# Graph layers of a two-part GNN: one row tile in 64, and the last tile, fetched row by row from the sync engine

## The chip, the cores and the metric

The kernel runs on one core of a Trainium2 chip. The metric is device time in microseconds (us) of one execution. The engines are named as in the profile: PE (TensorE matmul), PEld (its weight load), DVE (VectorE), ACT (ScalarE), POOL (GpSimd) and SP (SyncE, which here only issues transfers). A "q" behind a name is the engine's sequencer: the part that waits, computes addresses and issues, while the engine itself stays idle.

## The reference, cut to what matters

A graph of N = 3125 nodes with D = 256 features and E = 53125 edges (self-loops among them), each with 128 attributes. First a graph-attention layer with residual and layer norm; then five layers (L = 5) of the following, with a batch norm over the nodes and a residual after each; then residual and layer norm.

```
deg = 1 + number of edges with row == node;  dinv = deg ** -0.5
norm = dinv[row] * dinv[col]
for l in range(5):
    xl  = h @ W[l] + b[l]
    ee  = edge_attr @ We[l] + be[l]
    msg = norm * relu(xl[row] + ee)
    agg = zeros.at[col].add(msg)
    conv = agg + relu(xl + root[l]) / deg
    h = batchnorm_relu(conv) + h
```

The change concerns `xl[row]`: for each edge, one row of 256 floats is fetched from a table of 3125 rows in device memory.

## The kernel before, in words

Everything ahead of the five layers (the attention layer, the softmax sums, the transposed edge attributes) is done in the first 1085 us and is not touched.

**Tiles.** Edges are sorted by destination and stand in tiles of 128. There are NT = 416 tiles per layer, numbered t = 16 k + c, with k from 0 to KT - 1 = 25 and slot c from 0 to NC - 1 = 15. The last tile (k = 25, c = 15) holds only TAIL = 5 real edges.

**The start of a layer.** PE and DVE make the table: 25 tiles of 128 rows of h @ W + b, which SP stores to device memory (`gcn0_table`, 257 floats per row, the last one being dinv, in layer 0; `gcn_table`, 256 floats, after that). POOL waits until all stores have landed (`rows_moved`).

**The loop over tiles.** For each of the 416 tiles:
- POOL issues one indirect gather (L1141): 128 table rows, chosen by a column of `src_idx`, into slot c of `xg`. Before tile n it waits on `c_sum` until tile n - 16, which used the same slot, has been added.
- SP loads transposed edge attributes for four tiles at a time (L1101, 256 KB, `attr_in`, four such groups c // 4). It waits on `c_ee` until PE has used the group's old contents, which are 16 tiles older.
- PE multiplies the attributes with We (`edge_term`, L1167, three tiles ahead of `sums`) into one of four banks `ps`.
- DVE (`add_rows`) builds the one-hot matrix S (L1278) and adds the gathered rows to the edge term: L1287 writes `ring_a` and signals `c_sum`. In layer 0 it first copies dinv of the gathered rows (L1284), for four tiles in one copy, and waits for all four gathers before it.
- ACT applies relu and dinv (L1211), PE multiplies with S (`sums`, L1176), DVE adds the result to the accumulator (L1304).
- Once per k there is a small extra step for the root term (L1185, L1311, L1317), and DVE loads 16 start columns into registers (`TENSOR_LOAD`, L203).

**Order.** It is written out by hand. POOL's program is 416 gathers in a row per layer, without a loop. PE, ACT and DVE run `pipelined` (L79), a loop whose body is one k, thus 16 tiles. SP runs `Fori(1, KT)` (L1111), whose body is the four loads of one k; then it issues the first four loads of the next layer.

**The end of a layer.** When the last tile has been added, DVE, ACT and POOL do the batch norm and PE starts on the next table. Between the last addition of one layer and the first gather of the next lie about 41 us.

Of the kernel before, what the change touches and what calls it, by code (L numbers as in the profile page):

```python
# [49 lines left out]
SLOTS = 13  # L50
CG = -(-KT // 4)
UG = -(-N // (4 * P))
S_RING = 8
RESET = -1e38
NO_EDGE = -1e30
# [32 lines left out]
def program(nc, x, src, dst, edge_attr, edge_weight, W_l, b_l, W_r, b_r, att, bias,  # L88
# [3 lines left out]
    with ctx:  # L92
# [5 lines left out]
        def sem(name):  # L98
            return ctx.enter_context(nc.semaphore(name))
# [98 lines left out]
        def reuse(n):  # L198
            return n + 1
# [37 lines left out]
        bat_T, bat_copy = ring_sem("bat_T", NG), ring_sem("bat_copy", 2)  # L237
        bat_out = [ring_sem(f"bat_out{i}", 16) for i in range(2)]

        bc_mm, bc_copy = sem("bc_mm"), sem("bc_copy")  # L240
        ln_rden, ln_den, ln_part, ln_z, ln_mean, ln_d, ln_sq, ln_var, ln_sd, ln_rs, ln_out = [
            ring_sem(n, 2) for n in ("ln_rden", "ln_den", "ln_part", "ln_z", "ln_mean", "ln_d", "ln_sq", "ln_var",
                                     "ln_sd", "ln_rs", "ln_out")]
# [843 lines left out]
        def rows_before(c):  # L1087

            return 16 * G * (KT // 2) if c < 2 * NG else 0

        def slot_stores(l, q):
            return 16 * (KT + l * -(-(TT - q) // SLOTS))

        with nc.Block() as block:
            @block.sync
            def _(sp):
                def load(l, k):
                    for g in range(NG):
                        n = (l * KT + k) * NG + g
                        sp.wait_ge(c_ee, G * n + G)  # L1100
                        sp.dma_start(attr_in[:, g, :, :].rearrange("p j e -> p (j e)"),  # L1101
                                     attr_T[ds((k) * NG + g, 1), :, :].rearrange("k p e -> (k p) e")
                                     ).then_inc(cat_in[g], 16)

                load(0, 0)
                for l in range(L):
                    for t in range(TT):
                        sp.wait_ge(t_row, of(l * TT + t))
                        table = gcn_table if l else gcn0_table
                        sp.dma_start(table[t * P:t * P + P, 0:D], t_rows[:, t % SLOTS, :]).then_inc(rows_moved[t % SLOTS], 16)  # L1110
                    with sp.Fori(1, KT) as k:  # L1111
                        load(l, k)
                    if l < L - 1:
                        load(l + 1, 0)

                for t in range(TT):
                    rows = min(P, N - t * P)
                    sp.wait_ge(f_row, t + 1)
                    sp.dma_start(out[t * P:t * P + rows, :], t_rows[0:rows, t % SLOTS, :]).then_inc(rows_moved[t % SLOTS], 16)
                for q in range(SLOTS):  # L1120
                    sp.wait_ge(rows_moved[q], slot_stores(L + 1, q))

            @block.gpsimd
            def _(pool):
                for l in range(L):
                    if l == 0:
                        nc.gpsimd.memset(acc[:], 0.0).then_inc(acc_zero, UG)
                    else:
                        for j in range(UG):
                            pool.wait_ge(bn_norm, (l - 1) * UG + j + 1)  # L1130
                            if j % 2:
                                h = hT[:, :, ucols(j)]
                                nc.gpsimd.tensor_tensor(h, h, hb[j % 3][:, :, 0:ulen(j)], ALU.add).then_inc(h_pool, 1)
                            nc.gpsimd.memset(acc[:, :, j * U:min(NP, j * U + U)], 0.0).then_inc(acc_zero, 1)
                    for q in range(SLOTS):
                        pool.wait_ge(rows_moved[q], slot_stores(l + 1, q))
                    for t in range(NT):
                        n, c = l * NT + t, t % NC
                        if n >= NC:
                            pool.wait_ge(c_sum, n - NC + 1 + RING)  # L1140
                        pool.indirect_dma_start(xgd[:, c, :] if l else xg[:, c, :], None,  # L1141
                                                gcn_table if l else gcn0_table,
                                                bass.IndirectOffsetOnAxis(ap=src_idx[:, t:t + 1], axis=0)
                                                ).then_inc(rows_in_xg[c], 16)

                for j in range(1, UG, 2):
                    pool.wait_ge(bn_norm, (L - 1) * UG + j + 1)
                    h = x1T[:, :, ucols(j)]
                    nc.gpsimd.tensor_tensor(h, h, hb[j % 3][:, :, 0:ulen(j)], ALU.add).then_inc(h_pool, 1)

            @block.tensor
            def _(pe):
                for l in range(L):
                    for t in range(TT):
                        if l > 0 and t % 4 == 0:
                            wait_group(pe, l, t // 4)
                        pe.wait_ge(t_row, reuse(l * TT + t))
                        for a in range(HALVES):
                            last = nc.tensor.matmul(ps[t % RING][:, 0:D], hT[:, a, t * P:t * P + P],  # L1159
                                                    W_all[:, HALVES * l + a, :], start=(a == 0), stop=(a == HALVES - 1))  # L1160
                        last.then_inc(t_mm, 1)

                    def edge_term(k, c):
                        n = (l * KT + k) * NC + c

                        pe.wait_ge(cat_in[c // G], 16 * (l * KT + k + 1))
                        nc.tensor.matmul(ps[c % RING][:, 0:D], attr_in[:, c // G, c % G, :], We_all[:, l, :],  # L1167
                                         start=True, stop=True).then_inc(c_ee, 1)

                    def sums(k, c):  # L1170
                        n = (l * KT + k) * NC + c
                        pe.wait_ge(c_msg, of(n))
                        pe.wait_ge(c_acc, reuse(n))
                        o = ps[RING + c % 2]
                        for a in range(HALVES):
                            last = nc.tensor.matmul(o[:, a * P:a * P + P], ring_b[:, c % RING, a * P:a * P + P],  # L1176
                                                    S[:, c % RING, :], start=True, stop=True)
                        last.then_inc(c_mm, 1)

                    def root(k, c):  # L1180
                        if c == 2:
                            pe.wait_ge(r_relu, reuse(l * KT + k))
                            for o in range(HALVES):
                                for a in range(HALVES):
                                    last = nc.tensor.matmul(ps[6][:, o * P:o * P + P],  # L1185
                                                            W_all[:, HALVES * l + a, o * P:o * P + P],
                                                            hT[:, a, ds(k * P, P)], start=(a == 0), stop=(a == HALVES - 1))
                            last.then_inc(r_mm, 1)

                    pe.wait_ge(t_row, of((l + 1) * TT - 1))  # L1190
                    pipelined(pe, [(3, edge_term), (0, sums), (0, root)])

                for t in range(TT):
                    if t % 4 == 0:
# [8 lines left out]
            def _(act):  # L1203
                for l in range(L):
# [15 lines left out]
                                                            bias=root_b[:, 2 * l + a:2 * l + a + 1])  # L1220
                            last.then_inc(r_relu, 1)

                    pipelined(act, [(0, message), (0, root)])
                    for a in range(HALVES):
                        act.wait_ge(bn_mean, HALVES * l + a + 1)
                        nc.scalar.activation(junk, acc[:, a, 0:N], ACT.Square, bias=small[:, 4 * a:4 * a + 1],  # L1226
# [19 lines left out]
            def _(dve):  # L1246
# [13 lines left out]
                for l in range(L):  # L1260
# [11 lines left out]
                        rows(t)  # L1272
                    dve.wait_ge(acc_zero, UG * (l + 1))

                    def add_rows(k, c):
                        n, g = (l * KT + k) * NC + c, c // G
                        dve.wait_ge(c_mm, reuse(n))
# [3 lines left out]
                        if l == 0 and c % G == 0:  # L1281
                            for i in range(G):
                                dve.wait_ge(rows_in_xg[c + i], rows_before(c + i) + 16 * (l * KT + k + 1))
                            nc.vector.tensor_copy(dinv_src[:, ds(k * NC + c, G)].unsqueeze(2), xg[:, c:c + G, D:GW])  # L1284
                        elif l > 0:
                            dve.wait_ge(rows_in_xg[c], rows_before(c) + 16 * (l * KT + k + 1))
                        nc.vector.tensor_tensor(ring_a[:, c % RING, :], ps[c % RING][:, 0:D],  # L1287
                                                xgd[:, c, :] if l else xg[:, c, 0:D],
                                                ALU.add).then_inc(c_sum, 1)

                    base_of = [None] * NC
# [34 lines left out]
                    pipelined(dve, [(2, add_rows), (0, load_bases), (0, add), (0, root), (0, residual)])  # L1326

                    dve.wait_ge(c_acc, of((l + 1) * NT - 1, 2))
                    for a in range(HALVES):
# [62 lines left out]
```

## Time and profile before

| | us |
|---|---|
| time, median of 3 runs (lowest to highest) | 3971.61 (3968.61 to 3974.52) |
| profiled execution, time | 3968.2 |
| profiled execution, span (first to last instruction) | 3966.4 |
| busy over the span: PE / DVE / POOL / ACT | 3327.2 / 2938.5 / 2755.0 / 1680.2 |
| gathers of the five layers, L1141, x2080 | 1977.3 busy, 951 ns each |
| first and last gather of the five layers | 1111.2 to 3909.9 |

How to read it: the share of busy time is a mean over very different stages, so the busiest engine of the page need not be the one that sets the pace of the layers. "Idle before, releaser" says for how long an engine did nothing ahead of an instruction, and what ended that. "issue" means that it waited for nothing that the profile shows.

### The profile page before, as it was taken

How to read it: one execution, taken by the hardware profiler on the slowest of the kernel's cores; microseconds unless marked ns; L12 is line 12 of the kernel's file. 1: busy time of each engine (PE TensorE's matmuls, PEld its weight loads, DVE VectorE, ACT ScalarE, POOL GpSimd, SP SyncE). 2: the span in 40 equal slices, each digit the busy share in tenths (PEclk: the TensorE clock that was granted, in tenths of full speed). 3: DMA queues.
4: the chain of work that ended last, by engine and by line, in shares of the span. 5: the costliest groups of instructions: out<-in, count | busy, mean ns of one | idle time of the engine just before them, and what ended most of it. 6: DMA issues, size and time to landing. Idle time of an engine off the chain costs nothing.

```text
span 3966.4 us, 100334 instructions
## 1 busy us (share of the span) xinstructions
PE 3327.2 (84%) x22507; PEld 2773.1 (70%) x22507; DVE 2938.5 (74%) x8829; ACT 1680.2 (42%) x3911; POOL 2755.0 (69%) x3024
## 2 busy tenths in 40 slices
PE   7999995999888888788888788888788887888885
PEld 6999894999666666666666566666566665666663
DVE  4666667888767777677777677777677777787886
ACT  2444443555334444444444344444344444344444
POOL 4777773777467777577777577777577776677774
PEclk9999997999799999899999899999899998999997
DMA  6999993999255555455555355555355554555553
GB/s 216 304 303 305 301 312 124 330 331 329 74 151 155 157 157 157 118 152 158 156 157 157 118 156 158 157 157 156 117 157 156 158 158 123 150 157 157 157 157 94
DMA packets 392777, 718.77 MB, mean 181 GB/s; under 512 B 69150, under 2 KB 205164, under 8 KB 392569
## 3 DMA queue, kind: packets, MB, share of 16 engines
q0 software_dynamic: 120992, 330.73, 29.1%
q1 hardware_dynamic: 240921, 304.58, 24.6%
q10 hardware_dynamic: 30784, 82.59, 5.4%
q8 instruction: 26, 0.43, 0.0%
q14 instruction: 54, 0.44, 0.0%
HBM read 609.56 MB, written 108.07 MB: 181 GB/s over the span
## 4 chain that ended last, share of the span: by engine, by line
DMA 24%; POOL 12%; DVE 11%; issue 11%; PE 8%; DVEq 4%; ACT 2%; ACTq 0%; POOLq 0%
DMA xg<-gcn_table,src_idx 24%; POOL xg L1141 12%; DVE ring_a L1287 5%; PE ps L1176 3%; PE ps L1159 3%; DVE sums_den L1304 2%; DVEq L203 2%; PE ps L1167 2%; DVE S L1278 2%; ACT ring_b L1211 1%; DVE sums_den L1330 1%; PE ps L1185 1%; DVEq L1304 0%; DVEq L1278 0%; ACT xg L1226 0%
## 5 line engine op out<-in xcount | busy, mean ns | idle before, releaser
L1141 POOL DMA_INDIRECT xg<-gcn_table,src_idx x2080 | 1977.3, 951 | 713.2 <-issue 431.1
L1176 PEld LDWEIGHTS ps<-S,ring_b 128*128 128x128 f32 x8320 | 1154.2, 192 | 902.7 <-ACT ring_b L1211 547.7
L1211 ACT ACTIVATE ring_b<-ring_a,dinv_src 128x256 f32<-128x256 f32 x2080 | 1056.3, 508 | 1622.3 <-DVE ring_a L1287 1622.3
L1176 PE MATMUL ps<-S,ring_b 128*128 128x128 f32 x8320 | 1392.1, 291 | 413.9 <-ACT ring_b L1211 321.5
L1167 PE MATMUL ps<-conv,attr_in 128*128 128x256 f32 x4160 | 1253.6, 384 | 2.6 <-DVE bwd_max L1264 2.6
L1287 DVE TENSOR_TENSOR ring_a<-ps,xg 128x256 f32<-128x256 f32 x2080 | 876.5, 421 | 300.7 <-DMA xg<-gcn_table,src_idx 277.0
L1304 DVE TENSOR_TENSOR sums_den<-sums_den,ps 128x256 f32 x2080 | 862.0, 414 | 182.2 <-PE ps L1176 171.5
L1167 PEld LDWEIGHTS ps<-conv,attr_in 128*128 128x128 f32 x4160 | 638.3, 194 | 5.4 <-DVE bwd_max L1264 4.6
L1278 DVE TENSOR_SCALAR S<-iota_f,dst_rel 128x128 f32<-128x128 f32 x2080 | 636.2, 306 | 5.7 <-issue 0.2
L797 POOL TENSOR_TENSOR xg<-xg,ex_rows 128x256 f32<-128x256 f32 x416 | 243.2, 616 | 132.0 <-DMA xg<-x_l_stash 112.6
L565 PE MATMUL ps<-conv,sums_den 128*128 128x128 f32 x1664 | 313.6, 285 | 0.0
L911 DVE TENSOR_TENSOR sums_den<-sums_den,ps 128x384 f32 x416 | 229.2, 551 | 61.7 <-PE ps L850 35.6
L630 DVE TENSOR_TENSOR ring_a<-ps,fifths 128x256 f32<-128x256 f32 x416 | 175.2, 421 | 129.8 <-ACT fifths L606 128.5
L565 PEld LDWEIGHTS ps<-conv,sums_den 128*128 128x128 f32 x1664 | 268.1, 203 | 0.0
L848 PE MATMUL ps<-S,xg 128*128 128x128 f32 x1664 | 256.7, 277 | 7.1 <-POOL xg L797 5.5
L533 POOL DMA_INDIRECT xg<-x_l_rows,src_idx x208 | 206.1, 991 | 79.1 <-issue 45.7
L533 POOL DMA_INDIRECT sums_den<-x_l_rows,src_idx x208 | 204.6, 984 | 63.4 <-issue 45.1
L600 ACT CAST conv<-ps 128x128 f32<-128x128 bf16 x416 | 110.2, 265 | 319.8 <-PE ps L552 311.3
L577 PEld LDWEIGHTS ps<-att_w,ring_a 128*128 128x128 f32 x1664 | 228.5, 199 | 0.0
L848 PEld LDWEIGHTS ps<-S,xg 128*128 128x128 f32 x1664 | 220.1, 193 | 9.8 <-POOL xg L797 6.5
L577 PE MATMUL ps<-att_w,ring_a 128*128 128x8 f32 x1664 | 219.6, 241 | 0.0
L1159 PE MATMUL ps<-conv,hT 128*128 128x256 f32 x500 | 118.4, 402 | 59.3 <-DVE hT L1258 58.3
(201 smaller groups left out, 3078.0 us busy)
## 6 DMA issues: line engine op xcount, KB each, us to landing
attr_in<-attr_T SPq DMA_DIRECT2D x520, 256.0 KB
sums_den<-xr_table SPq DMA_DIRECT2D x416, 128.0 KB
xg<-x_l_stash SPq DMA_DIRECT2D x104, 512.0 KB, 5.7
xg<-gcn_table,src_idx POOLq DMA_INDIRECT x2080
x_l_stash<-xg ACTq DMA_DIRECT2D x52, 512.0 KB
x_l_stash<-sums_den ACTq DMA_DIRECT2D x52, 512.0 KB
attr_T<-attr_out ACTq DMA_DIRECT2D x104, 256.0 KB, 5.2
attr_in<-in_edge_attr SPq DMA_DIRECT2D x78, 256.0 KB, 5.9
```

The source lines that it names most:

```text
L533: pool.indirect_dma_start(xg_rows(slot), None, x_l_rows, bass.IndirectOffsetOnAxis(ap=src_idx[:, n:n + 1], axis=0)).then_inc(rows_in_xg[sl ...
L565: last = nc.tensor.matmul(o[:, a * P:a * P + P], xr_ring[:, c, a * P:a * P + P], ST_a[:, c % S_RING, :], start=False, stop=True)
L577: last = nc.tensor.matmul(ps[6 + c // 8][:, c * H:c * H + H], ring_a[:, c % RING, a * P:a * P + P], att_w[:, a, :], start=(a == 0), stop=( ...
L797: nc.gpsimd.tensor_tensor(rows, rows, ex_rows[:, cc // NC, c * H:c * H + H].unsqueeze(2).to_broadcast([P, H, C]), ALU.mult).then_inc(b_rea ...
L848: nc.tensor.matmul(o[:, a * P:a * P + P], xgd[:, c, a * P:a * P + P], S[:, c % RING, :], start=True, stop=True)
L1141: pool.indirect_dma_start(xgd[:, c, :] if l else xg[:, c, :], None, gcn_table if l else gcn0_table, bass.IndirectOffsetOnAxis(ap=src_idx[: ...
L1167: nc.tensor.matmul(ps[c % RING][:, 0:D], attr_in[:, c // G, c % G, :], We_all[:, l, :], start=True, stop=True).then_inc(c_ee, 1)
L1176: last = nc.tensor.matmul(o[:, a * P:a * P + P], ring_b[:, c % RING, a * P:a * P + P], S[:, c % RING, :], start=True, stop=True)
L1211: nc.scalar.activation(ring_b[:, c % RING, :], ring_a[:, c % RING, :], ACT.Relu, scale=dinv_src[:, ds(k * NC + c, 1)]).then_inc(c_msg, 1)
L1278: nc.vector.tensor_scalar(S[:, c % RING, :], iota_f[:], dst_rel[:, ds(k * NC + c, 1)], None, ALU.is_equal)
L1287: nc.vector.tensor_tensor(ring_a[:, c % RING, :], ps[c % RING][:, 0:D], xgd[:, c, :] if l else xg[:, c, 0:D], ALU.add).then_inc(c_sum, 1)
L1304: nc.vector.tensor_tensor(to, to, halves(RING + c % 2, P), ALU.add).then_inc(c_acc, 1)
```

## The change

In each layer seven of the 416 tiles are no longer gathered by POOL: the last tile of each span of 64 (tiles 63, 127, 191, 255, 319, 383) and tile 415, of which only the five real rows are fetched. SP fetches them, one transfer per row, with the row number in a register. To do so it keeps the numbers of these edges in one partition of `attr_out`; before each batch of ten rows it loads ten of them into registers. The rows go to `stage`, one half for the 64th tiles, the other for the last tile. Between batches SP issues the attribute loads as before, one group of four tiles after each batch. Since the one buffer is used for all 64th tiles, a span's first batch waits (on `c_sum`) until the tile before the span has been added; DVE waits for all 128 rows at the span's last tile.

Two more things change with it. The loops of PE, ACT and DVE now have a body of 64 tiles in place of 16 (416 is six bodies and 32 tiles; those 32 are written out). And in layer 0 DVE copies dinv for each tile by itself, and waits only for that tile's rows.

```diff
+SPAN = 4 * NC
+SPANS = NT // SPAN
+ROWS_EACH = 10
...
+        row_numbers = attr_out[0:1, :, :].rearrange("p s e -> p (s e)").bitcast(I32)
+        sync_rows = stage[:, 0, 0:GW]
+        last_rows = stage[:, 1, 0:GW]
...
+                    sp.dma_start(row_numbers[:, 0:SPANS * P].rearrange("p (q e) -> p q e", q=SPANS),
+                                 numbers.unsqueeze(0)).then_inc(row_numbers_in, 16)
+                    sp.dma_start(row_numbers[:, SPANS * P:SPANS * P + TAIL],
+                                 src[FULL * P:E].rearrange("(a e) -> a e", a=1)).then_inc(row_numbers_in, 16)
+                    for q in range(SLOTS):
+                        sp.wait_ge(rows_moved[q], slot_stores(l + 1, q))
+                    sp.wait_ge(row_numbers_in, before_rows + 32 * (l + 1))
+                    width = D if l else GW
+
+                    def fetch_rows(col, n, to, first, done):
+                        found = nc.values_load_multi_w_load_instructions(
+                            row_numbers[0:1, col], engines=(SP,), min_val=0, max_val=N - 1,
+                            skip_runtime_bounds_check_because="row numbers of the input lie below N")[1]
+                        for i in range(n):
+                            sp.dma_start(to[first + i:first + i + 1, 0:width], table[ds(found[i], 1), 0:width]).then_inc(done, 16)
...
+                    fetch_rows(slice(SPANS * P, SPANS * P + TAIL), TAIL, last_rows, 0, last_rows_in)
+                    with sp.Fori(0, SPANS) as kk:
+                        sp.wait_ge(c_sum, l * NT + kk * SPAN + RING)
+                        for i in range(SPAN // G):
+                            r = i * ROWS_EACH
+                            if r < P:
+                                fetch_rows(ds(kk * P + r, min(ROWS_EACH, P - r)), min(ROWS_EACH, P - r), sync_rows, r,
+                                           layer_rows_in[l])
+                            load_group(l, kk * (SPAN // NC) + 1 + i // NG, i % NG)
+                    for k in range(SPANS * (SPAN // NC) + 1, KT):
                         load(l, k)
...
                     for t in range(NT):
+                        if t % SPAN == SPAN - 1 or t == NT - 1:
+                            continue
                         n, c = l * NT + t, t % NC
...
-                    pipelined(pe, [(3, edge_term), (0, sums), (0, root)])
+                    pipelined(pe, by_tile([(3, edge_term), (0, sums), (0, root)]), NT, SPAN)
...
+                        arrived(kk, cc)
+                        if l == 0:
+                            deg = from_sync[:, D:GW] if from_sync is not None else xg[:, c, D:GW]
+                            nc.vector.tensor_copy(dinv_src[:, ds(k * NC + c, 1)], deg)
```

POOL's program of one layer, before (`xg<-gcn_table` is the gather; it stands once with its count):

```order
L1134 MEMSET sums_den 128x2x256
L1141 DMA xg<-gcn_table,src_idx 128x256 x416
L1134 MEMSET sums_den 128x2x512
L1133 TENSOR_TENSOR hT<-hT,attr_out 128x2x512
L1134 MEMSET sums_den 128x2x512 x2
```

And now:

```order
L1199 MEMSET sums_den 128x2x256
L1208 DMA xg<-gcn_table,src_idx 128x256 x409
L1199 MEMSET sums_den 128x2x512
```

Seven gathers of the row have gone; nothing stands in their place on POOL.

SP's loop in the layers, before: its whole body is four attribute loads, each behind register arithmetic (ISA) and a wait for PE (`c_ee`).

```order
L1101 ISA [waits c_ee]
L1101 DMA attr_in<-attr_T 128x512
L1100 ISA
L1101 ISA [waits c_ee]
L1101 DMA attr_in<-attr_T 128x512
L1111 REGISTER_ALU
L1111 COMPARE_AND_BRANCH
```

And now, the start of the body (layer 0, where a row has 257 floats); TENSOR_LOAD is the load of ten row numbers into registers, and the pair of ISA and `stage<-gcn_table` is one row:

```order
L1167 ISA
L1158 ISA [waits c_sum]
L1158 TENSOR_LOAD attr_out
L1162 ISA
L1162 DMA stage<-gcn_table 1x257
L1162 ISA
L1162 DMA stage<-gcn_table 1x257
L1162 ISA
L1162 DMA stage<-gcn_table 1x257
L1162 ISA
```

Ahead of each of the first 13 of the body's 16 attribute loads there now stand one TENSOR_LOAD and ten such pairs (eight in the 13th); the last three loads follow one another. The body has 16 loads in place of four.

## Rows read from the trace of the kernel before

**Rows 1.** The page: head and busy times.

```profile
span 3966.4 us, 100334 instructions
PE 3327.2 (84%) x22507; PEld 2773.1 (70%) x22507; DVE 2938.5 (74%) x8829; ACT 1680.2 (42%) x3911; POOL 2755.0 (69%) x3024
```

**Rows 2.** Chain of waits at layer 1's end: start us, length us, what.

```profile
2201.45 3.24 DMA xg<-gcn_table,src_idx
2204.78 0.43 DVE ring_a L1287
2205.21 0.94 POOL xg L1141
2206.15 0.30 issue
2206.45 4.12 DMA xg<-gcn_table,src_idx
2210.67 0.44 DVE ring_a L1287
...
2212.68 0.43 DVE sums_den L1304
```

**Rows 3.** Instructions of L1141, layer 1: duration ns min/median/max, first and last start; its idle time.

```profile
L1141 POOL DMA_INDIRECT xg<-gcn_table,src_idx x416: 942/946/1180, 1686.7 to 2206.5; - x139
its engine sat idle before it (us, times) until:
  issue: 85.3, 280
  DVE ring_a L1287: 41.1, 135
```

**Rows 4.** The same of layer 0.

```profile
L1141 POOL DMA_INDIRECT xg<-gcn_table,src_idx x416: 952/957/1204, 1111.2 to 1636.5; - x139
```

**Rows 5.** Chain of waits and DVE's timeline at layer 0's end.

```profile
1636.52 3.58 DMA xg<-gcn_table,src_idx
...
1640.30 0.42 DVE L1287 TENSOR_TENSOR ring_a<-ps,xg 128x256 f32<-128x256 f32 x1
...
1641.15 0.42 DVE L1287 TENSOR_TENSOR ring_a<-ps,xg 128x256 f32<-128x256 f32 x1
...
1645.38 0.42 DVE L1304 TENSOR_TENSOR sums_den<-sums_den,ps 128x256 f32 x1 [0.44 <-PE ps L1176]
```

**Rows 6.** Windows, layer 1: length, busy PE, PEld, DVE, ACT, POOL, PE clock, DMA share, GB/s.

```profile
1686.73:2213.10 526.37, 445.62 (x2696) 343.93 (x2696) 407.87 (x1299) 222.10 (x468) 394.24 (x416) 1.00 0.53 156
```

**Rows 7.** SP's own waits in layer 1: us in total, times, longest.

```profile
SPq L1101 <- PE ps L1167: 456.0, 104, 10.6
```

**Rows 8.** SP's timeline in the attention stage, and the pieces of L542 and L543.

```profile
70.63 5.63 SPq L543 DMA_DIRECT2D sums_den<-xr_table  x10
L542 SPq ALU_OP  x416: 32/37/54, 70.4 to 593.6; - x139
L543 SPq FUSED_REGOPS  x416: 37/37/48, 70.5 to 594.0; - x139
L543 SPq MOVE sums_den<-xr_table x416: 29/29/38, 70.5 to 594.0; - x139
L543 SPq DMA_DIRECT2D sums_den<-xr_table x416: 332/333/705, 70.6 to 594.1; - x139
```

**Rows 9.** SP's timeline, first 17 us: transfers of 2 and of 10 parameter rows.

```profile
13.89 0.25 SPq L332 DMA_DIRECT2D prm_rows<-in_L_gnn_att  x1
14.18 0.25 SPq L332 DMA_DIRECT2D prm_rows<-in_L_gnn_bias  x1
14.47 0.28 SPq L332 DMA_DIRECT2D prm_rows<-in_L_gnn_b  x1
14.80 0.33 SPq L332 DMA_DIRECT2D prm_rows<-in_L_gnn_be  x1
```

**Rows 10.** The same, just before: L324 moves 103 rows, L326 one row of 5.

```profile
3.72 0.26 SPq L324 DMA_DIRECT2D conv<-in_src  x1
4.02 1.77 SPq L326 DMA_DIRECT2D conv<-in_src  x1
...
6.20 0.31 SPq L324 DMA_DIRECT2D conv<-in_dst  x1
6.55 3.99 SPq L326 DMA_DIRECT2D conv<-in_dst  x1
```

**Rows 11.** Register loads of 16 values, L203, on SP.

```profile
L203 SPq TENSOR_LOAD <-base_i x26: 968/973/1204, 69.1 to 574.3; - x26
```

**Rows 12.** SP's pieces of an attribute load and of its loop.

```profile
L1101 SPq DMA_DIRECT2D attr_in<-attr_T x520: 327/333/430, 1085.5 to 3890.6; - x174
L1100 SPq FUSED_REGOPS  x375: 46/46/57, 1110.4 to 3885.4; - x188
L1111 SPq COMPARE_BRANCH  x125: 40/45/45, 1134.8 to 3891.0; - x125
```

**Rows 13.** Loads into attr_in: from issue to landing.

```profile
DMA to landing us min/median/max: 1.7/5.3/7.0
```

More of the change, by code:

```diff
@@ L238, in program @@
         bat_out = [ring_sem(f"bat_out{i}", 16) for i in range(2)]
-        bc_mm, bc_copy = sem("bc_mm"), sem("bc_copy")
+        bc_mm, bc_copy, last_blank = sem("bc_mm"), sem("bc_copy"), sem("last_blank")
         ln_rden, ln_den, ln_part, ln_z, ln_mean, ln_d, ln_sq, ln_var, ln_sd, ln_rs, ln_out = [
@@ L1089, in rows_before, with by_sync, is_last, of_span @@
             return 16 * G * (KT // 2) if c < 2 * NG else 0
+        layer_rows_in, row_numbers_in, last_rows_in = stash_out[0:L], stash_out[L], stash_out[L + 1]
+        before_rows = 16 * (KT // 2)
+        row_numbers = attr_out[0:1, :, :].rearrange("p s e -> p (s e)").bitcast(I32)
+        sync_rows = stage[:, 0, 0:GW]
+        last_rows = stage[:, 1, 0:GW]
+        def by_sync(kk, cc):
+            return cc == SPAN - 1
+        def is_last(kk, cc):
+            return isinstance(kk, int) and kk * SPAN + cc == NT - 1
+        def of_span(kk, cc):
+            return kk * (SPAN // NC) + cc // NC, cc % NC
+        def gathers_before(l, kk, cc):
+            c = cc % NC
+            if c < NC - 1:
+                return l * KT + kk * (SPAN // NC) + cc // NC
+            return l * (KT - SPANS - 1) + kk * (SPAN // NC - 1) + cc // NC
+        def by_tile(stages):
+            return [(lead, lambda kk, cc, stage=stage: stage(*of_span(kk, cc))) for lead, stage in stages]
         def slot_stores(l, q):
@@ L1096, in _, with load_group @@
             def _(sp):
+                def load_group(l, k, g):
+                    n = (l * KT + k) * NG + g
+                    sp.wait_ge(c_ee, G * n + G)
+                    sp.dma_start(attr_in[:, g, :, :].rearrange("p j e -> p (j e)"),
+                                 attr_T[ds((k) * NG + g, 1), :, :].rearrange("k p e -> (k p) e")
+                                 ).then_inc(cat_in[g], 16)
                 def load(l, k):
                     for g in range(NG):
[L1099 to L1103, printed above, removed]
+                        load_group(l, k, g)
                 load(0, 0)
@@ L1110, in _ @@
                         sp.dma_start(table[t * P:t * P + P, 0:D], t_rows[:, t % SLOTS, :]).then_inc(rows_moved[t % SLOTS], 16)
-                    with sp.Fori(1, KT) as k:
+                    numbers = src[(NC - 1) * CH:(NC - 1) * CH + SPANS * (SPAN // NC) * P].rearrange(
+                        "(q i e) -> q i e", i=SPAN // NC, e=P)[:, SPAN // NC - 1, :]
+                    sp.dma_start(row_numbers[:, 0:SPANS * P].rearrange("p (q e) -> p q e", q=SPANS),
[13 more added lines that the diff above has]
+                    if l == 0:
+                        sp.wait_ge(last_blank, 1)
+                    fetch_rows(slice(SPANS * P, SPANS * P + TAIL), TAIL, last_rows, 0, last_rows_in)
[8 more added lines that the diff above has]
+                    for k in range(SPANS * (SPAN // NC) + 1, KT):
                         load(l, k)
@@ L1124, in _ @@
             def _(pool):
+                nc.gpsimd.memset(last_rows, 0.0).then_inc(last_blank, 1)
                 for l in range(L):
@@ L1221, in root @@
                             last.then_inc(r_relu, 1)
-                    pipelined(act, [(0, message), (0, root)])
+                    pipelined(act, by_tile([(0, message), (0, root)]), NT, SPAN)
                     for a in range(HALVES):
@@ L1273, in _, with arrived, add_rows @@
                     dve.wait_ge(acc_zero, UG * (l + 1))
-                    def add_rows(k, c):
+                    def arrived(kk, cc):
+                        if by_sync(kk, cc):
+                            dve.wait_ge(layer_rows_in[l], before_rows + 16 * P * (kk + 1))
+                        elif is_last(kk, cc):
+                            dve.wait_ge(last_rows_in, before_rows + 16 * TAIL * (l + 1))
+                        else:
+                            c = cc % NC
+                            dve.wait_ge(rows_in_xg[c], rows_before(c) + 16 * (gathers_before(l, kk, cc) + 1))
+                    def add_rows(kk, cc):
+                        k, c = of_span(kk, cc)
                         n, g = (l * KT + k) * NC + c, c // G
+                        from_sync = sync_rows if by_sync(kk, cc) else last_rows if is_last(kk, cc) else None
                         dve.wait_ge(c_mm, reuse(n))
@@ L1280, in add_rows @@
                         dve.wait_ge(c_ee, of(n, NC))
[L1281 to L1288, printed above, removed]
+                        arrived(kk, cc)
+                        if l == 0:
+                            deg = from_sync[:, D:GW] if from_sync is not None else xg[:, c, D:GW]
+                            nc.vector.tensor_copy(dinv_src[:, ds(k * NC + c, 1)], deg)
+                        got = from_sync[:, 0:D] if from_sync is not None else xgd[:, c, :] if l else xg[:, c, 0:D]
+                        nc.vector.tensor_tensor(ring_a[:, c % RING, :], ps[c % RING][:, 0:D], got,
                                                 ALU.add).then_inc(c_sum, 1)
@@ L1324, in residual @@
                                                     ALU.add).then_inc(x1_sum, 1)
-                    pipelined(dve, [(2, add_rows), (0, load_bases), (0, add), (0, root), (0, residual)])
+                    pipelined(dve, [(2, add_rows)] + by_tile([(0, load_bases), (0, add), (0, root), (0, residual)]), NT, SPAN)
                     dve.wait_ge(c_acc, of((l + 1) * NT - 1, 2))
```

## The prediction

> **What bounds the kernel now.** I read the page's head and busy times first [rows 1]: PE 84%, DVE 74%, POOL 69%. These are means over all stages, so I went to the layers, where the change is. The chain of waits at a layer's end [rows 2] goes through a gather: issued by POOL, 3.24 us until the rows are there, DVE's addition, the next gather. The instructions of L1141 in layer 1 [rows 3] say who sets the pace: 416 gathers start between 1686.7 and 2206.5, so 519.8 / 415 = 1.2525 us from one to the next, of which 0.946 is the gather. What ends POOL's idle time is mostly "issue" (85.3 us over 280), and DVE only 41.1 us over 135, which is also 0.30 each: the same short gap whoever is named. POOL is never really held. In layer 0 [rows 4] it is 525.3 / 415 = 1.266. The window of layer 1 [rows 6] shows what the others could do: PE is busy 445.62 us for 416 tiles, 1.07 a tile, at full clock (1.00); DVE 407.87, 0.98 a tile. At bursts DVE takes a tile in 0.85 (1640.30 to 1641.15) [rows 5]. So a layer lasts as long as POOL issues gathers, and a gather left out is worth a whole period, as long as PE, DVE and SP follow.
>
> **Removed from POOL.** Seven gathers a layer. Layers 1 to 4: 7 x 1.2525 = 8.8 us each; layer 0: 7 x 1.266 = 8.9. Together 4 x 8.77 + 8.86 = 43.9 us. The new pace is 63 x 1.2525 / 64 = 1.233 a tile, above PE's 1.07, so the other engines' work stays beside it.
>
> **The end of a layer.** Now the last gather's start and the last addition lie 2212.68 - 2206.45 = 6.23 us apart [rows 2]. Afterwards the last gather is that of tile 414, whose rows are added 2204.78 - 2201.45 = 3.33 us after its start; tile 415's are there already and follow 0.86 later; then 2212.68 - 2210.67 = 2.01 to the end: 6.2, nothing won. In layer 0 it is 1645.38 - 1636.52 = 8.9 now [rows 5], since four tiles wait for the last gather of the four. With a wait for each tile 3.68 + 0.86 + 2.01 = 6.6, so 2.2 won (bounds 0 and 2.9). The smaller copies of dinv in layer 0 (416 for 104) lie in DVE's idle quarter of a microsecond per tile.
>
> **Added on SP.** This is the real question: SP has 456.0 us of waiting in a layer of 526 [rows 7], and almost all of it is to be filled. Per body of 64 tiles: 128 rows, 13 register loads, 16 attribute loads. The pieces, from SP's dense stretch [rows 8]: ten transfers in 5.63 us are (5.63 - 0.33) / 9 = 0.589 each, made of 0.037 + 0.037 + 0.029 + 0.333 = 0.436, which leaves 0.153 for four gaps, 0.038 each.
> - One row: register arithmetic 0.037, MOVE 0.029, transfer D, three gaps 0.115: 0.181 + D. No row of the trace has this transfer undisturbed. From below: two rows take 0.25 [rows 9]. From above: 128 rows take 0.333 [rows 8], ten rows 0.28 to 0.33 [rows 9]. One row is nearest to two rows; I take 0.253. That is 0.434 a row, 55.5 us for 128; at 0.333 it is 65.8.
> - One register load: 16 values take 0.973 [rows 11]. Ten take between 0.61 (all of it per value) and 0.97 (none of it). I take the middle, 0.79. With its arithmetic and two gaps (0.113) 0.90, times 13: 11.7 us; bounds 9.4 and 14.1.
> - One attribute load: 0.333 + 0.046 + 0.037 + 0.029 and four gaps, 0.597 [rows 8, 12]; 16 are 9.6. The loop's end is 0.3 [rows 12].
>
> Sum R = 55.5 + 11.7 + 9.6 + 0.3 = 77.1 us a body; bounds 74.8 and 89.7 (both prices at their worst). POOL needs 63 x 1.2525 = 78.9. So SP just fits, with 1.8 us to spare.
>
> Within a body SP is late and recovers: a batch with its attribute load takes 0.90 + 4.34 + 0.60 = 5.84 against 4.93 for four tiles. The 13th load, for tile 64 and the next three, goes out after 12 x 5.84 + 4.97 = 75.1 us and lands 5.3 later [rows 13], at 80.4, while tile 64 is due at 78.9. The same tile's last fetched row goes out just before. DVE is then some 2 us late. That is hidden: POOL waits only on the tile 16 back, 16 x 1.2525 = 20.0 us less the 3.3 by which DVE follows, so DVE may be 16.7 us late before POOL notices, and DVE and PE recover at least 1.233 - 1.07 = 0.16 a tile. At a layer's end 32 tiles without fetched rows leave 5 us of such recovery. I charge 0.4 us a layer for what may be left, 2 us (bounds 0 and 5).
>
> The Trainium skill ("Runtime: NRT & Kernel Launch", section "Instruction fetch mechanics") gives a register load about 200 ns per register. By that, ten values would take 2.0 us and R would be 92.9; this trace disagrees, since 16 values take 0.973, at most 61 ns a value, and the measurement decides.
>
> The row numbers' two transfers at a layer's start, and the five rows of the last tile (5 x 0.434 = 2.2 us on SP), stand ahead of the first body, where SP has the time until tile 16: nothing. POOL's one memset of `stage` is done while PE makes the first table: nothing.
>
> **Sum.** 3968.2 (the profiled execution) - 43.9 - 2.2 + 2 = 3924.1. It lies 3.4 below the median of the runs, so I predict 3928 us.
>
> **Rivals.**
> 1. SP becomes the bound. If R is above 78.9, attribute loads and rows are late by R - 78.9 more in each body, the 16 slots fill up and POOL is held: 5 layers x 6 bodies = 30 us for each microsecond of R. It turns from a gain to a loss at R = 78.9 + 46 / 30 = 80.4. For it: the margin is 1.8 us, and one priced piece is multiplied by 128; 26 ns more on a row are enough to be at the threshold. With a register load of 0.97 alone R = 79.4, 15 us lost, 3943: still faster. With D = 0.333 alone R = 87.3: 252 - 46 = +206, 4178. Halfway for D (0.293), R = 82.2: 99 - 46 = +53, 4025. Against it: the transfers of L332 and the small one of 2 rows both take 0.25 [rows 9].
> 2. One-row transfers are slow by nature. The only ones in the trace, L326, hold SP for 1.77 and 3.99 us [rows 10]. At 1.77 R is 128 x 1.95 + 21.6 = 271, 30 x 192 = 5770 us more, some 9700 us. Against it: each follows L324 with 103 rows, itself issued in 0.26 and 0.31, so the wait looks like L324's, handed on; and the transfer of 2 rows right behind the third of them takes 0.25.
> 3. The longer bodies break something. SP's body grows from 4 loads to some 480 instructions, DVE's and PE's by a factor of four. Now SP's branch costs 0.045 and is followed at once [rows 12]. If each branch back had to fetch its target first, the price is bounded by 0 and by a landing, 1.7 to 7.0 us [rows 13]. On DVE, PE and ACT it is hidden by the same 16.7 us. On SP it adds to R: with 1.7, 78.8 and no loss; with 5.3, 82.4: 105 - 46 = +59, 4031. The Trainium skill (same page and section) says that a taken branch whose target lies outside the window held by the engine stalls for such a fetch; no loop of this trace is long enough on SP to show it.
> 4. PE becomes the bound instead of POOL, so that nothing is won: 3968 to 3972. Against it: 1.07 busy a tile for a pace of 1.233 [rows 6], and SP's, POOL's and DVE's records show no long wait for it.
>
> **Chances.** The forecast 0.56 (own range 3918 to 3945); rival 1 in its mild form, within 0.2%, 0.05; rival 1 as a loss 0.23; rival 2 0.03; rival 3 as a loss 0.08; rival 4 0.04. The measurement of this kernel can tell about 0.2%, 8 us, from no change. Faster 0.57 (rival 1 just above 78.9 adds one hundredth), same 0.09, slower 0.34. The range reaches from 3916 up into rival 1, to 4110 (R = 84.9, three quarters of the way to D = 0.333), which leaves out the worst of rivals 1 and 3, and rival 2.
>
> **What the profile afterwards would show.** Right: 409 gathers a layer still 1.25 apart with gaps of 0.30, first to last start 511 us; SP's one-row transfers at 0.25 in steps of 0.43; register loads near 0.8; SP still waiting on `c_sum` at the start of each body; DVE waiting a few microseconds around every 64th tile at most. Wrong: gathers held for microseconds by DVE's L1364, DVE waiting for `stage` or for PE's edge term, PE for `attr_in`, SP without waits: rival 1. The same with single long gaps of SP at its branch: rival 3. Steps of 2 us per row: rival 2. What would make it wrong most easily is the price of a row.

## The result, and the profile after

The changed kernel takes 4279.94 us (median of 4 runs, 4276.25 to 4285.44) against 3971.72 before: 308 us slower, ratio 1.0777, 95% interval 1.0759 to 1.0796. The prediction was 3928, with a range up to 4110. Its rival 1, SP becomes the bound, is what happened, and much further than the range allowed.

The page of the changed kernel, head, busy times and two parts of the queues and of the chain that ended last:

```profile
span 4274.5 us, 111708 instructions
PE 3401.8 (80%) x22507; PEld 3027.4 (71%) x22507; DVE 2903.7 (68%) x9141; ACT 1686.9 (39%) x3911; POOL 2728.9 (64%) x2990
...
q14 instruction: 436, 3.57, 0.3%
...
SPq 40%; issue 15%; PE 12%; DMA 3%; DVE 3%; ACT 1%; DVEq 0%; POOL 0%; ACTq 0%; POOLq 0%
```

The chain of the kernel before:

```profile
DMA 24%; POOL 12%; DVE 11%; issue 11%; PE 8%; DVEq 4%; ACT 2%; ACTq 0%; POOLq 0%
```

Beside [rows 1]: every engine has a smaller share of a longer span (only PE's weight load goes from 70% to 71%), and POOL's 2755.0 us have become 2728.9. 40% of the chain is SP's sequencer, which had no part of it before, and SP is an engine that counts as never busy in the first line. Looking only at busy shares one finds nothing.

The gathers of layer 1, to be held beside [rows 3], and that layer's window beside [rows 6]:

```profile
L1208 POOL DMA_INDIRECT xg<-gcn_table,src_idx x409: 940/946/1195, 1744.2 to 2318.2; - x137
...
  DVE ring_a L1364: 103.3, 142
  issue: 98.5, 267
```

```profile
1744.20:2332.50 588.30, 464.23 (x2696) 402.98 (x2696) 396.35 (x1299) 223.50 (x468) 388.90 (x409) 0.90 0.48 140
```

A gather still takes 0.946, but 409 of them need 574.0 us where 416 needed 519.8. DVE's part in POOL's idle time has gone from 41.1 to 103.3 us, and now these are real waits, up to 4.1 us each (last number of the first line below). The layer lasts 588 us in place of 526; five times 62 is the whole loss.

Who holds DVE? Waits of layer 1 show the last link (us in total, times, longest):

```profile
POOL xg L1208 <- DVE ring_a L1364: 103.3, 142, 4.1
PEld ps L1234 <- DMA attr_in<-attr_T: 92.7, 38, 4.2
PE ps L1234 <- DMA attr_in<-attr_T: 85.2, 35, 4.0
```

PE waits for edge attributes that SP has issued late. And SP's own sequence around the end of a body, from the chain of waits (start us, length us, what; shorter pieces left out):

```profile
1998.80 1.11 SPq L1158
...
2002.04 0.35 issue
...
2005.21 2.24 SPq L1158
...
2007.62 0.27 SPq L1162
2008.08 0.23 SPq L1162
2008.49 0.23 SPq L1162
2008.90 0.23 SPq L1162
...
2011.90 3.21 DMA attr_in<-attr_T
2015.15 1.22 PE ps L1234 x2
...
2020.85 3.44 issue
2024.48 1.13 SPq L1158
```

L1158 is a register load of ten row numbers: 1.11 us, then 2.24. L1162 is a row: 0.23, in steps of 0.41. The first register load of a new body starts at 2024.48, behind 3.44 us after the branch in which SP does nothing. The body before began its first one at 1931.67, so a body takes 92.8 us there, and 92.4 in the median. POOL needs 78.9.

```profile
L1162 SPq DMA_DIRECT2D stage<-gcn_table x3865: 224/228/303, 1115.6 to 4184.7; - x194
L1158 SPq TENSOR_LOAD <-attr_out x395: 691/1133/2281, 1114.7 to 4180.9; - x198
```

The body against the prediction's bill, in us (mean of 25 bodies, counted from one first register load to the next):

| piece | predicted | in the trace after |
|---|---|---|
| 128 rows | 128 x 0.434 = 55.5 | 53.1, a median step of 0.412 |
| 13 register loads | 13 x 0.79 = 10.3 | 6 x 1.12 + 6 x 2.24 + 0.69 = 20.8 |
| their arithmetic and gaps | 1.5 | 1.8 |
| 16 attribute loads | 9.6 | 10.6 |
| loop's end | 0.3 | 0.2, and 3.7 in which nothing runs |
| gaps of 0.35 inside the body | none | 1.3 |
| waits for PE at the last attribute load | none | 0.8 (1.7 in the body shown) |
| sum | 77.1 | 92.4 |

Two pieces make 14 of the 15 us: register loads 10.5, the branch 3.7. The row, on which the rivals rested, came out cheaper than priced. All but 0.8 us of the body is SP's own work and stops, so SP is the bound. Around that small wait PE is mostly at the lower of its two clock levels: it has had no work for 3.2 us, is granted 0.56 of its clock from 2015.15 to 2019 (two matmuls of L1234 in 0.85 us), and 1.00 after that (0.43). Over the layer the granted clock is 0.90, where [rows 6] had 1.00; since SP hardly waits for PE, this is at most a small part of the loss.

### The profile page after: what moved, and what is told of

It is laid out like the page before. It is cut to its first block, busy times and chain, and to the rows that moved or that the text cites. A ratio compares the mean times of both kernels' runs of the same rounds, so it can differ in the third digit from the quotient of the medians.

```text
span 4274.5 us, 111708 instructions
## 1 busy us (share of the span) xinstructions
PE 3401.8 (80%) x22507; PEld 3027.4 (71%) x22507; DVE 2903.7 (68%) x9141; ACT 1686.9 (39%) x3911; POOL 2728.9 (64%) x2990
## 4 chain that ended last, share of the span: by engine, by line
SPq 40%; issue 15%; PE 12%; DMA 3%; DVE 3%; ACT 1%; DVEq 0%; POOL 0%; ACTq 0%; POOLq 0%
SPq L1162 23%; SPq L1158 13%; PE ps L1234 4%; PE ps L1243 4%; SPq L1132 4%; PE ps L1226 3%; DMA attr_in<-attr_T 3%; DVE sums_den L1406 1%; PE ps L1252 1%; DVE sums_den L1380 1%; DVE ring_a L1364 1%; SPq L1131 0%; ACT xg L1293 0%; ACT ring_b L1278 0%; DMA xg<-gcn_table,src_idx 0%
## 5 line engine op out<-in xcount | busy, mean ns | idle before, releaser
L1208 POOL DMA_INDIRECT xg<-gcn_table,src_idx x2045 | 1946.9, 952 | 1008.8 <-DVE ring_a L1364 520.9
L1234 PE MATMUL ps<-conv,attr_in 128*128 128x256 f32 x4160 | 1370.1, 414 | 476.2 <-DMA attr_in<-attr_T 472.9
L1243 PEld LDWEIGHTS ps<-S,ring_b 128*128 128x128 f32 x8320 | 1311.8, 206 | 447.9 <-ACT ring_b L1278 136.9
L1234 PEld LDWEIGHTS ps<-conv,attr_in 128*128 128x128 f32 x4160 | 686.0, 207 | 519.2 <-DMA attr_in<-attr_T 513.2
L1364 DVE TENSOR_TENSOR ring_a<-ps,xg 128x256 f32<-128x256 f32 x2045 | 852.2, 417 | 54.5 <-DMA xg<-gcn_table,src_idx 50.9
L1356 DVE TENSOR_SCALAR S<-iota_f,dst_rel 128x128 f32<-128x128 f32 x2080 | 625.1, 301 | 81.0 <-issue 72.9
L536 POOL DMA_INDIRECT xg<-x_l_rows,src_idx x208 | 209.3, 1006 | 79.1 <-issue 43.9
L1252 PE MATMUL ps<-hT,conv 128*128 (+1 forms) x1040 | 172.1, 320 | 0.0
```

## The experiments

**A register load's place.** In the change, the load at column 10 i of a body takes 1.10 to 1.14 us for even i up to 10 and 2.23 to 2.28 for odd i. Theory at first: a load that crosses a 64-byte line is done twice. The change's batches start at columns 0, 10, 20, ...; here each starts at a multiple of 16:

```diff
-                                fetch_rows(ds(kk * P + r, min(ROWS_EACH, P - r)), ...
+                                fetch_rows(ds(kk * P + i % 8 * 16, min(ROWS_EACH, P - r)), ...
```

> Batches of ten row numbers as in the change, but each register load starts at a multiple of 16 columns, so that none crosses a 64-byte line. The row numbers of most batches are then those of other edges (the messages of the 64th tiles are not the reference's); number and size of all loads and transfers stay. Theory (SP's sequence is the bound; a load that crosses a 64-byte line costs twice): the six loads of 2.24 us in each body fall to 1.12, the body from 92.3 to 85.6 us, and the time to about 4080 us. Rival (the length of ten, not the place, makes loads slow; the alternation comes from something else, such as transfers in flight): loads stay at 1.12 and 2.24, time 4280.

Measured: 4063.36 us (ratio 1.0227, 1.0191 to 1.0263). The loads:

```profile
L1158 SPq TENSOR_LOAD <-attr_out x395: 715/1112/1163, 1115.1 to 3965.0; - x198
```

The maximum has gone from 2281 to 1163 ns, a body takes 85.3 us, and 217 of the 308 us are back although every transfer and every load is still there (225 if each kernel is held against the kernel before that was measured along with it, 3980.37 here). So the place of the ten numbers alone costs some 220 us. Which rule of place it is, this run can't tell.

**Lengths and places by themselves.** 60 register loads ahead of the last layer's rows, three of each kind, at columns 0, 16 and 32 plus an offset. The kernel ran once, 4382.65 us; only its loads are read:

```diff
+                        for first, n in ((0, 1), (0, 2), (0, 4), (0, 5), (0, 8), (0, 10), (0, 12), (0, 16), (8, 8), (8, 16),
+                                         (10, 10), (6, 10), (7, 10), (1, 2), (15, 2), (1, 8), (0, 6), (0, 9), (2, 4), (3, 4)):
+                            for again in range(3):
+                                found = nc.values_load_multi_w_load_instructions(
+                                    row_numbers[0:1, 16 * again + first:16 * again + first + n], engines=(SP,), ...
+                                sp.dma_start(fifths[done:done + 1, 0, 0:D], table[ds(found[0], 1), 0:D]).then_inc(...)
```

> The change with 60 extra register loads on SP ahead of the last layer's rows, lengths 1 to 16 at several places relative to a 64-byte line, each followed by one row transfer. The time is about 60 to 100 us above the change's and says nothing. Theory (line crossing): 10 values at offset 0 take 1.12, at offsets 7 and 10 2.24, at offset 6 (ends on the line) 1.12; 8 values at offset 0, 8 and 1 take 0.69; 16 at offset 0 0.97, at offset 8 twice; 2 values at offset 15 twice those at offset 1. Rival (a load is cut into pieces of powers of two): 8 and 16 at any place are cheap, 9, 10 and 12 dear, and offset 6 and 7 do not differ.

The line of these loads, in ten narrow windows, in this order: 4, 8, 10, 12, 16 values at offset 0; 16 at 8; 10 at 6; 2 at 15; 8 at 1; 4 at 2 (duration ns min/median/max):

```profile
L1172 SPq TENSOR_LOAD <-attr_out x3: 529/542/605, 3651.8 to 3653.9; - x3
L1172 SPq TENSOR_LOAD <-attr_out x3: 760/779/912, 3658.6 to 3661.4; - x3
L1172 SPq TENSOR_LOAD <-attr_out x3: 1182/1192/1252, 3662.8 to 3666.2; - x3
L1172 SPq TENSOR_LOAD <-attr_out x3: 976/984/985, 3667.8 to 3670.7; - x3
L1172 SPq TENSOR_LOAD <-attr_out x3: 1202/1202/1204, 3672.1 to 3675.4; - x3
L1172 SPq TENSOR_LOAD <-attr_out x3: 1199/1202/1209, 3680.7 to 3684.1; - x3
L1172 SPq TENSOR_LOAD <-attr_out x3: 2296/2297/2297, 3694.0 to 3699.5; - x3
L1172 SPq TENSOR_LOAD <-attr_out x3: 693/697/698, 3714.0 to 3716.3; - x3
L1172 SPq TENSOR_LOAD <-attr_out x3: 1890/1892/1896, 3717.8 to 3722.5; - x3
L1172 SPq TENSOR_LOAD <-attr_out x3: 1096/1097/1099, 3733.4 to 3736.6; - x3
```

The first theory falls: 10 values at offset 6 end on the 64-byte line and still take 2.30; 16 values at offset 8 cross it and take the same 1.20 as at offset 0; 2 values across the line (offset 15) take 0.70, as at offset 1. The change's own trace spoke against it too: columns 40 to 49 of a body cross a line and are of the fast kind. The rival of powers of two falls too, with 8 values at offset 1 at 1.89. What fits the medians of all twenty kinds within 0.06 us: 0.3 us, and 0.2 for each value, except that where the load starts at a multiple of four values (16 bytes), each four take 0.22 together. Then 4 give 0.52, 8 give 0.74, 16 give 1.18; 12 are three fours, 0.96; 10 are two fours and two singles, 1.14, and so dearer than 12; and 10 from offset 6, 7 or 10 are ten singles, 2.3. It explains why the change's loads alternate: column 10 i is a multiple of four for even i alone. The rule is read off these rows; how the chip does it was not looked into, nor why the 16 values of [rows 11] took 0.97 in another stage and not 1.20.

**The branch.** SP's loop written out:

```diff
-                    with sp.Fori(0, SPANS) as kk:
+                    for kk in range(SPANS):
```

> The change with SP's loop of six bodies written out, so that SP has no branch in a layer; all else as in the change. Theory: the 2.9 to 4.5 us after each of SP's branches go, all other pieces stay; bodies of 88.7 in place of 92.3 us, time about 4170 us. Rival (the gap behind the branch is slack that SP would spend waiting for PE anyway): 4280, with new waits of SP at the next attribute loads.

Measured: 4090.18 us (ratio 1.0283, 1.0266 to 1.03), 80 us better than expected. A body takes 85.5. The gaps of 3.0 to 4.5 us behind the branches back have gone as expected; what was overlooked is that with a constant address an attribute load needs no arithmetic: the line now has one form only,

```profile
L1132 SPq DMA_DIRECT2D attr_in<-attr_T x520: 327/363/1112, 1090.5 to 4013.0; - x174
```

with no register operation or move beside it as in [rows 12]. By the records of the two traces, 3.7 us a body go with the gap, 3.9 with this arithmetic and 1.3 with that of the register loads. That is more than the 6.9 by which a body is shorter, since SP's waits grow from 0.8 to 2.9 us a body. One of them is new, at the start of each body, for the sum of the tile before it (us in total, times, longest, over all layers):

```profile
SPq L1158 <- DVE ring_a L1364: 48.8, 30, 2.6
```

So the rival is true for some 2 us a body, and of this run's 190 us less than half is the branch's.

**The longer bodies of the other engines.** POOL gathers all tiles again, SP has its old loop; only the bodies of 64 tiles and the copies of dinv stay:

```diff
-                        if t % SPAN == SPAN - 1 or t == NT - 1:
-                            continue
...
+                    with sp.Fori(1, KT) as k:
+                        load(l, k)
```

> Only the longer loop bodies of PE, ACT and DVE (64 tiles) and the copy of dinv for each tile in layer 0; POOL gathers all 416 tiles and SP loads as before the change. Theory (their fetches after a branch are hidden by the 16 slots): 3970 us, within 0.2% of before, though single gaps of some 4 us appear on DVE and PE behind the branches. Rival (the branches' gaps reach the end): 25 to 30 branches of 4 us, up to 4090.

Measured: 3982.01 us beside 3980.37 for the kernel before, measured along with it, ratio 1.0001 (0.9989 to 1.0012). The gaps are there, in layer 1 (the last line is that of the kernel before):

```profile
POOL xg L1174 <- issue: 86.5, 284, 0.3
...
DVE S L1322 <- issue: 21.2, 5, 4.6
...
DVE S L1278 <- issue: 0.2, 1, 0.2
```

DVE stands still five times, up to 4.6 us, where before it was 0.2 once, and POOL's gaps stay at 0.3. The 16 slots hide it, as the prediction had said of DVE, PE and ACT.

**What seven gathers are worth.** No register loads and no rows on SP; the seven tiles use what an older gather left in their slot, so their messages are not the reference's:

```diff
-                            r = i * ROWS_EACH
-                            if r < P:
-                                fetch_rows(...)
...
-                        from_sync = sync_rows if by_sync(kk, cc) else last_rows if is_last(kk, cc) else None
+                        from_sync = None
```

> The change without SP's row transfers and register loads; the seven tiles of a layer that POOL leaves out take what an earlier gather left in their slot of xg, so their messages are not the reference's. SP's loop and the longer bodies stay. It measures what seven gathers a layer are worth. Theory: POOL's period stays 1.2525, 43.9 us less and 2 at layer 0's end, 3926 us (ratio 0.9884). Rival (PE or DVE sets the pace as soon as POOL is relieved): 3940 to 3972.

Measured: 3933.72 us, ratio 0.9902 (0.9886 to 0.9919), 38.9 less than before (3972.63). All five layers' gathers:

```profile
L1203 POOL DMA_INDIRECT xg<-gcn_table,src_idx x2045: 942/947/1248, 1116.4 to 3876.4; - x186
```

From first to last start 2760.0 us, against 2798.7 before: 38.7 won. POOL remains the bound, and this is the floor for every version that fetches the seven tiles elsewhere. 7 of the 46 us forecast are missing. The first gather starts 5 us later than in [rows 4], at 1116.4 us, and so does PE's first matmul for the first table (1090.6 in place of 1085.5): these 5 us are lost ahead of the layers, for a cause that was not followed. The seven gathers themselves shorten the five layers by 39.0 us, from first to last start, where 43.9 was forecast.

**Fewer and aligned register loads.** Eight batches of 16, one before every second attribute load:

```diff
-ROWS_EACH = 10
+ROWS_EACH = 16
...
+                            r = i // 2 * ROWS_EACH
+                            if i % 2 == 0:
+                                fetch_rows(ds(kk * P + r, ROWS_EACH), ROWS_EACH, sync_rows, r, layer_rows_in[l])
```

> The change with eight batches of 16 row numbers, one before every second attribute load, in place of thirteen of ten; SP's loop of six bodies stays. Theory (a register load costs 0.3 us, 0.22 for each aligned group of four values and 0.2 for each other one; SP's sequence is the bound only above 78.9 us a body): register loads 8 x 1.1 = 9 us in place of 20.8, a body of some 77 us of SP's own, so POOL sets the pace again at 78.9; time about 3930 us. Rival (the one-row transfers or their batches themselves hold the layer, by traffic or by the order among SP's loads): clearly above before, 3990 or more, since all 128 rows a body stay.

Measured: 3936.99 us, ratio 0.9909 (0.9892 to 0.9926).

```profile
L1158 SPq TENSOR_LOAD <-attr_out x245: 707/1137/1180, 1115.7 to 3831.8; - x123
```

A load of 16 takes 1.14, as one of ten did, but there are eight: 9.1 us a body in place of 20.8. All 3865 rows, the branch and its gap are still there. The rival, that the rows themselves hold the layer, falls. Body 79.9 us: SP just keeps up with POOL.

Sixteen batches of eight (`ROWS_EACH = 8`, nothing else):

> The change with sixteen batches of eight row numbers, one before every attribute load. Theory: each register load is aligned and takes 0.7, 16 x 0.7 = 11.2 in place of 20.8, three more batches bring 0.4 of arithmetic; a body of about 81 us, 2 above POOL's pace, so most of the gain is lost but not all: 3940 to 3960 us. Rival as in the run of sixteen: 4000 or more.

Measured: 4002.45 us, ratio 1.0073 (1.0056 to 1.009), 42 us above the top of what was expected, and inside what the rival had named (4000 or more).

```profile
L1158 SPq TENSOR_LOAD <-attr_out x485: 684/691/728, 1119.7 to 3908.4; - x162
```

The loads take the 0.69 expected, 11.1 us a body, but the body is 82.4 in place of 81, and the time for a body of that length was set too low: the table below gives 27 us for each microsecond above 79.9, thus 4005. SP's own records and stops fill 82.0 us of the mean body of 82.7, so it is again its length that sets the pace. Around a body's end DVE now waits for the last rows, since the batches reach to the 16th group. From 1680 to 2300 us:

```profile
DVE ring_a L1364 <- DMA stage<-gcn_table: 52.4, 6, 11.7
```

The time does not need these waits, but this run doesn't separate them from the longer body.

**Both remedies.** 16 at a time, SP's bodies written out (the two edits above together):

> Batches of 16 and SP's six bodies written out. Theory: no branch (3.4 us) and no register arithmetic for the attribute loads (3.7 us), a body of 69 to 70 us, 9 us below POOL's pace: 3926 us, that is before less 46; no better than without rows at all. Rival (rows on SP cost something beyond SP's own time): above the run without rows by more than 0.2%.

Measured: 3935.52 us, ratio 0.9909 (0.9892 to 0.9925), as without rows (0.9902, 0.9886 to 0.9919): the intervals overlap, so 773 rows a layer cost nothing that can be told. SP waits again for others in layer 1, as it should when it is not the bound:

```profile
SPq L1132 <- PE ps L1233: 80.9, 50, 5.5
SPq L1158 <- DVE ring_a L1363: 11.8, 6, 2.5
```

The same with eight at a time:

> Batches of eight and SP's bodies written out. Theory: the body of 82.4 us measured with the loop loses the branch's gap (3.4) and the arithmetic of the attribute loads (3.7), 75 us, below POOL's 78.9: 3936 us. Rival (sixteen batches a body cost more than their time on SP, since one stands before every attribute load): between 3950 and 4002.

Measured: 3931.67 us, ratio 0.9895 (0.9878 to 0.9913), the fastest of all kernels here, though not clear of the other one. So the rival of the run with the loop is out: sixteen batches by themselves do no harm once the body is short enough. POOL is back at the pattern of [rows 3], never held for longer than the usual gap in layer 1:

```profile
POOL xg L1208 <- issue: 83.9, 275, 0.3
...
POOL xg L1208 <- DVE ring_a L1364: 40.5, 133, 0.3
```

**Slow loads, half the rows.** Every other row left out (zeros stay in the buffer), all slow register loads, loop and branch kept:

```diff
-                        for i in range(n):
+                        for i in range(0, n, 2 if done is not last_rows_in else 1):
...
-                            dve.wait_ge(layer_rows_in[l], before_rows + 16 * P * (kk + 1))
+                            dve.wait_ge(layer_rows_in[l], before_rows + 8 * P * (kk + 1))
```

> The change with every other one of the 128 row transfers of a 64th tile left out (the other rows of the buffer stay zero, so the messages are not the reference's); all register loads, with their 1.12 and 2.24 us, SP's loop and its branch stay. Theory (only the length of SP's body counts): 64 x 0.412 = 26.4 us less in a body, 66 us, far below POOL's pace: 3935 us, as without rows. Rival (the slow register loads stop the layer wherever they stand, for instance by holding back the attribute load behind them): above 3960.

Measured: 3932.56 us, ratio 0.9902 (0.9885 to 0.9919). A load of 2.24 us in front of an attribute load stops nothing; only the length of the whole body counts. A body of 66 us of SP's own is as good as one without rows.

The kernels in one table; the body is the median time from one start of SP's body to the next in the trace.

| kernel | body, us | time, us | ratio to before |
|---|---|---|---|
| half the rows | 79.2 | 3932.56 | 0.9902 |
| eights, written out | 79.2 | 3931.67 | 0.9895 |
| sixteens, written out | 79.2 | 3935.52 | 0.9909 |
| sixteens, loop | 79.9 | 3936.99 | 0.9909 |
| eights, loop | 82.4 | 4002.45 | 1.0073 |
| tens, aligned, loop | 85.3 | 4063.36 | 1.0227 |
| tens, written out | 85.5 | 4090.18 | 1.0283 |
| the change | 92.4 | 4279.94 | 1.0777 |

Up to 79 or 80 us POOL sets the body and the time is flat; from there to the change it rises by (4280 - 3937) / (92.4 - 79.9) = 27 us for each microsecond, near the 30 of rival 1.

## Why the prediction was wrong

- **What bounds the kernel before: right. What a gather is worth: right in kind, set somewhat high.** 43.9 + 2.2 was forecast; without rows 38.9 came.
- **Other engines' longer bodies, nothing: right**, ratio 1.0001, with the gaps on DVE that rival 3 described and the cover that was named.
- **The row: right in kind, priced a little high**, 0.434 against 0.412. Its transfer takes 0.228, near the two-row row of [rows 9], and nothing like the 1.77 and 3.99 of [rows 10]. Rival 2 is out.
- **The register load: this step failed.** The sum took the middle, 0.79, of bounds 0.61 and 0.97, both made from one row of 16 values. Measured were 1.12 and 2.24, above both bounds, 10.5 us a body. What was wrong is the assumption that ten values can't cost more than sixteen. [rows 11] shows loads that start at multiples of 16 values; the change's do not, and that difference stood in the diff. With the right prices, 20.8 in place of 10.3, the same sum gives 87.6 and, by 30 us each above 78.9, 261 - 46 = 215 us slower.
- **The Trainium skill's figure was waved aside wrongly.** The Trainium skill ("Runtime: NRT & Kernel Launch", "Instruction fetch mechanics") gives about 200 ns a register, for register loads that the runtime puts in. The estimate by it was R = 92.9, and 92.4 was measured, partly by chance. The runs agree with the figure for every value outside an aligned four: 8 at offset 1 take 1.89, 10 at offset 6 take 2.30. They disagree for aligned fours, 0.22 for four, and that alone is what [rows 11] showed.
- **SP's branch, nothing: this step failed too.** It was in the prediction as rival 3 with 0.08. The gap is 3.0 to 4.5 us, within the bounds 1.7 to 7.0. [rows 12] shows a branch of 0.045 for a body of 18 records; at 477 records the next instruction comes 3.7 us later in the mean. The gap goes with the branch, and the instruction queue of the profile's page falls from 436 packets to 374 when SP's loop is written out (54 before the change, 277 with the longer bodies of PE, ACT and DVE alone). The Trainium skill (same page and section) says that a taken branch whose target lies outside the window held waits for a fetch; these runs agree. On SP the gap was worth at most 3.7 x 27 = 100 us.
- **The range.** It added the extremes of the priced pieces, which gave R up to 89.7, and then cut the top off. The cost of 30 us for each microsecond of R was known and the margin 1.8; a range to 4110 allowed R only 84.9.
- **How late SP may be: right in form.** The knee lies at 79 to 80, as forecast, and 79.9 still gave the full gain.

## What to carry to other kernels

An engine whose sequence is filled from 13% to 98% is the new bound until shown otherwise: write its bill per body with every instruction's own price, and take a price only from a row with the same alignment, length and loop size. Load registers in multiples of four values that start at a multiple of four, as many at once as possible. Where an engine is near its limit, write its loop out: it saves the gap behind the branch and, with constant addresses, the arithmetic in front of each transfer.

## What the runs showed of the hardware that was not expected

- A register load on SP: 0.3 us, 0.2 for each value, 0.22 for four together if the load starts on a multiple of 16 bytes. 16 values in 0.97 to 1.20, ten in 1.12 to 1.19 or 2.24 to 2.30.
- A transfer of one row of 1 KB is issued in 0.228 us and follows the last in steps of 0.41 with its address arithmetic; 3865 of them took nothing measurable from the gathers beside them.
- Behind a taken branch over a body of 477 records SP stands still for 3.0 to 4.5 us, behind one over 18 for 0.12, and DVE over 64 tiles for up to 4.6.
- Where its code runs straight on, SP stops for about 0.35 us at every 128th record of the profile (run with its loop written out), some 1.3 us in a body here.
